# Inputs of a GNN, LSTM and attention block laid out in DRAM by load

## What was changed

x goes to DRAM by stream and batch, the LSTM weights by transfer, as four tensors where there were two. The SBUF tiles, the loads' sizes, their order and their queues are the same, and so is all the work behind them.

```diff
-def graph_block(nc, x_nat, x_t, adj_t, gcn_w, adj_q, wih_t, whh_t, lstm_b, qkv_w, out):
+def graph_block(nc, x_nat, x_t, adj_t, gcn_w, adj_q, wih_t, whh_t, wih_rest, whh_rest, lstm_b, qkv_w, out):
...
             for b in range(SB):
-                sp.dma_start(xn[:, 0, batch_tiles(b)], x_nat[:, 0, batch_tiles(b)]).then_inc(x_nat_in[0][b], 16)
+                sp.dma_start(xn[:, 0, batch_tiles(b)], x_nat[0, b]).then_inc(x_nat_in[0][b], 16)
             sp.dma_start(gcn[:], gcn_w).then_inc(gcn_w_in, 16)
             sp.dma_start(lstm_bias[:], lstm_b).then_inc(lstm_b_in, 16)
-            sp.dma_start(wih[:, 0:SPLIT_P], wih_t[:, 0:SPLIT_P]).then_inc(wih_in, 16)
-            sp.dma_start(whh[:, 0:1], whh_t[:, 0:1]).then_inc(whh_in, 16)
-            sp.dma_start(wih[:, SPLIT_P:], wih_t[:, SPLIT_P:]).then_inc(wih_rest_in, 16)
-            sp.dma_start(whh[:, 1:], whh_t[:, 1:]).then_inc(whh_rest_in, 16)
+            sp.dma_start(wih[:, 0:SPLIT_P], wih_t).then_inc(wih_in, 16)
+            sp.dma_start(whh[:, 0:1], whh_t).then_inc(whh_in, 16)
+            sp.dma_start(wih[:, SPLIT_P:], wih_rest).then_inc(wih_rest_in, 16)
+            sp.dma_start(whh[:, 1:], whh_rest).then_inc(whh_rest_in, 16)
             sp.dma_start(xt[:], x_t).then_inc(x_t_in, 16)
...
             act.dma_start(adjt[:], adj_t).then_inc(adj_t_in, 16)
             for b in range(SB):
-                act.dma_start(xn[:, 1, batch_tiles(b)], x_nat[:, 1, batch_tiles(b)]).then_inc(x_nat_in[1][b], 16)
+                act.dma_start(xn[:, 1, batch_tiles(b)], x_nat[1, b]).then_inc(x_nat_in[1][b], 16)
...
-        "wih_t": gate_weights(L0_gnn_Wih),
-        "whh_t": gate_weights(np.asarray(L0_gnn_Whh)[1:]),
+        "wih_t": gate_weights(np.asarray(L0_gnn_Wih)[0:SPLIT_P]),
+        "whh_t": gate_weights(np.asarray(L0_gnn_Whh)[1:2]),
+        "wih_rest": gate_weights(np.asarray(L0_gnn_Wih)[SPLIT_P:]),
+        "whh_rest": gate_weights(np.asarray(L0_gnn_Whh)[2:]),
...
-            "x_nat": np.ascontiguousarray(mine.reshape(STREAMS, TILES, P, D).transpose(2, 0, 1, 3)),
+            "x_nat": np.ascontiguousarray(mine.reshape(STREAMS, SB, HALF_T, P, D).transpose(0, 1, 3, 2, 4)),
```

More of the change, by code:

```diff
@@ L951 @@
     args = [nc.dram_tensor(name, in_maps[0][name].shape, F32, kind="ExternalInput").ap()
-            for name in ("x_nat", "x_t", "adj_t", "gcn_w", "adj_q", "wih_t", "whh_t", "lstm_b", "qkv_w")]
+            for name in ("x_nat", "x_t", "adj_t", "gcn_w", "adj_q", "wih_t", "whh_t", "wih_rest", "whh_rest", "lstm_b", "qkv_w")]
     args.append(nc.dram_tensor("out", (P, STREAMS, SB, T), F32, kind="ExternalOutput").ap())
```

## The computation

```python
h = relu(layernorm(x))                                  # x [32, 256, 128]
# first block: two graph convolutions, then LSTMs over windows of p = 1..4 rows
h = relu(adj @ (h @ Wg0 + bg0)); h = relu(adj @ (h @ Wg1 + bg1))
for p in range(1, 5):
    wins = h[:, :nw * p].reshape(B * nw, p, H)          # nw = 256 // p
    h[:, p-1::p] = lstm_last(Wih[p-1], Whh[p-1], bih[p-1], bhh[p-1], wins)
x = x + h
# second block: 4 heads of 32, masked by adj == 0
q, k, v = split(relu(layernorm(x)) @ W)
x = x + softmax(q @ k.T / sqrt(32) + where(adj == 0, -inf, 0)) @ v
```

## The kernel as it stood

| what | value |
|---|---|
| time, median of 3 runs | 94.95 us (94.83 to 95.41) |
| the profiled execution's own time | 95.0 us |
| its span on the slowest core | 93.2 us (cores 90.0 to 93.2) |
| PE busy | 81.9 us, 88% |
| VectorE busy | 70.7 us, 76% |
| ScalarE busy | 63.1 us, 68% |
| GpSimd busy | 11.7 us, 13% |
| HBM read | 3.82 MB |
| HBM written | 0.52 MB |
| stretch of the loads | from 0.7 us to about 17 us of the span |
| chain by engine | PE 50%, ACT 23%, DVE 16%, DMA 6% |

### One profiled run, no edit

The page is one execution under the profiler, slowest core; times in us unless marked ns, Lnnn a source line. Parts: engine busy times, 40 slices in busy tenths (PEclk is TensorE's granted clock), DMA queues, the critical chain, the costliest instruction groups (busy, mean ns, idle before and its releaser), DMA issues.

```text
span 93.2 us, 1882 instructions; the slowest of 8 cores (90.0 to 93.2 us)
## 1 busy us (share of the span) xinstructions
PE 81.9 (88%) x611; PEld 67.3 (72%) x611; DVE 70.7 (76%) x260; ACT 63.1 (68%) x203; POOL 11.7 (13%) x21
## 2 busy tenths in 40 slices
PE   4958796979999999999999999999588995999950
PEld 1314594869999899999999999777256874766620
DVE  1029999229699994856989797784999999999980
ACT  0502450248698959977867788372999999999910
POOL 3005499500000000000020000220002000000000
PEclk9999999999999999999999999999999999999999
DMA  1998998000000000000000000000000000001031
GB/s 19 224 201 159 276 418 330 11 0 0 11 0 4 0 0 0 0 7 0 0 0 0 0 0 7 0 0 4 0 0 0 7 4 0 0 0 56 7 106 62
DMA packets 2601, 4.46 MB, mean 48 GB/s; under 512 B 416, under 2 KB 1696, under 8 KB 2592
## 3 DMA queue, kind: packets, MB, share of 16 engines
q1 hardware_dynamic: 2160, 3.82, 14.5%
q10 hardware_dynamic: 432, 0.52, 1.7%
HBM read 3.82 MB, written 0.52 MB: 47 GB/s over the span
## 4 chain that ended last, share of the span: by engine, by line
PE 50%; ACT 23%; DVE 16%; DMA 6%; issue 2%; POOL 1%
ACT probs L695 14%; PE gate_ps L508 11%; PE gate_ps L549 10%; PE gate_ps L505 8%; DMA xn<-x_nat 6%; ACT gate L666 4%; PE work_ps L471 4%; DVE stats L715 2%; PE work_ps L625 2%; PE gate_ps L605 2%; PE gate_ps L523 2%; DVE h_nat L748 2%; PE work_ps L605 2%; ACT probs_t L706 2%; DVE mv L719 1%
## 5 line engine op out<-in xcount | busy, mean ns | idle before, releaser
L666 ACT ACTIVATE gate<-gate_ps,gate_bias 128x128 f32<-128x128 f32 (+2 forms) x78 | 26.4, 412 | 7.4 <-PE gate_ps L549 4.6
L508 PE MATMUL gate_ps<-h_t,wih 128*128 128x128 f32 (+1 forms) x104 | 16.8, 295 | 0.0
L695 ACT ACTIVATE probs<-probs,neg_max 128x256 f32<-128x256 f32 x32 | 15.9, 512 | 0.0
L508 PEld LDWEIGHTS gate_ps<-h_t,wih 128*128 128x128 f32 x104 | 14.7, 189 | 0.4 <-issue 0.2
L549 PE MATMUL gate_ps<-h_step,whh 128*128 128x128 f32 (+1 forms) x80 | 12.7, 294 | 0.0
L549 PEld LDWEIGHTS gate_ps<-h_step,whh 128*128 128x128 f32 x80 | 10.8, 190 | 0.7 <-issue 0.3
L673 ACT ACTIVATE tanh_c<-cell 128x256 f32<-128x256 f32 (+2 forms) x22 | 7.8, 360 | 2.7 <-DVE cell L807 2.0
L408 POOL TENSOR_TENSOR rstd<-veps,minus_half 128x2 f32<-128x2 f32 x4 | 2.8, 690 | 50.1 <-DVE veps L722 50.1
L874 DVE CUSTOM_DVE_ANT_0 probs<-work_ps,mask 128x256 f32<-128x256 f32 x16 | 6.0, 420 | 1.3 <-PE work_ps L593 1.2
L645 ACT ACTIVATE h_nat<-h_nat,rstd 128x128 f32<-128x128 f32 x8 | 2.7, 392 | 6.3 <-POOL rstd L402 5.1
L695 ACT ACTIVATION_READ_ACCUMULATOR probs<-probs,neg_max 128x1 f32 x32 | 6.6, 205 | 0.0
(11 more groups left out here) (143 smaller groups left out, 187.5 us busy)
## 6 DMA issues: line engine op xcount, KB each, us to landing
wih<-wih_t SPq DMA_DIRECT2D x2, 512.0 KB, 9.5
whh<-whh_t SPq DMA_DIRECT2D x1, 512.0 KB, 10.4
xt<-x_t SPq DMA_DIRECT2D x1, 512.0 KB, 10.0
out<-y_t SPq DMA_DIRECT2D x4, 128.0 KB, 1.8
adjt<-adj_t ACTq DMA_DIRECT2D x1, 256.0 KB, 6.0
xn<-x_nat SPq DMA_DIRECT2D x2, 128.0 KB, 5.8
xn<-x_nat ACTq DMA_DIRECT2D x2, 128.0 KB, 6.5
whh<-whh_t SPq DMA_DIRECT2D x1, 256.0 KB, 9.2
```

The costliest lines, as they stand in the source:

```text
L508: last = mm(gate_ps[s][:, part, at:at + n], wih[:, p - 1, g, :], window(s, i), start=first, stop=FIRST[i], skip_group_check=True)
L666: nc.scalar.activation(gate[:, s, i % 2, g, 0:n], gate_ps[s][:, part, at:at + n], ACT.Tanh, bias=gate_bias[:, p - 1, g:g + 1], scale=(1.0 ...
L695: last = nc.scalar.activation(probs[:, s, stage[2], qt, :], probs[:, s, stage[2], qt, :], ACT.Exp, scale=-1.0, bias=neg_max[:, s, b, qt, h ...
```

## Expected

The prediction took the chain through the first x block's load, then VectorE and later other engines, as the bound. Packets gave 0 and DRAM order perhaps 0.3 us; 94.95 less about 0.15 made 94.8 us, range 93.9 to 95.4.

## Measured

Run time went down by 0.59%.

| | before | after |
|---|---|---|
| median of 20 runs | 95.62 us | 94.89 us |
| ratio after/before | | 0.9941 (95%: 0.9913 to 0.9969) |
| the profiled execution's own time | 95.0 us | 94.44 us |
| span of the slowest core | 93.2 us | 92.7 us |
| spans of the other cores | 90.0 to 93.2 us | 92.0 to 92.4 us |

What follows compares the result with a forecast made beforehand.

Steps and rivals of the forecast that it cites:

- the way to a clear gain: At the start: strided 1 KB reads also slow adj, so everything moves up 1.3 us, to 93.6 us; over 1% faster given 0.20.
- the one place where the loads reach the end: The chain runs through the first x block's load, issued at 0.74 us, for 5.64 us, then from 6.41 us through VectorE.
- The weights were said to give nothing: LSTM weight loads: the chain's whole 6% DMA share is the first x block, so weights give nothing however early.
- Stride was said not to be what holds the rate low: Early loads: the rate grows from 173 GB/s (8 to 10 us) to 422 (12 to 14 us) while strided weights still move.
- the same landing time of adj and x: Early loads: contiguous adjt takes 6.0 us to land beside 5.8 us for strided x, used as evidence against stride.
- A cap of 0.4 us: TensorE first uses normalised x at 8.94 us; matmuls waiting for adjt end at 8.53 us, limiting gain unless adjt lands sooner.
- The sum: Whole kernel: removed packets 0, better DRAM order perhaps 0.3 us; 94.95 less about 0.15 gives 94.8 us.
- the arrival of x: First x block's load: better order in DRAM takes perhaps 0.3 us off its 5.64 us.
- The fear of contiguous blocks bunching on fewer parts of memory: All eight cores' blocks bunch, the first lands 1 us later, paid in full: 96.0 us; over 1% slower given 0.10.

## Review

### Why the time fell by 0.6%, and what the prediction had right and wrong

The main cause is the layout of x, and in it the distance of 4 KB between the 1 KB rows that one load reads. With x alone laid out by load the kernel took 0.9895 of the time before (0.984 to 0.9951); with the LSTM weights alone 1.0012 (0.9967 to 1.0057). With x in one tensor as before but its rows 5 KB apart it took 0.9932, the whole change 0.9941. With the four blocks apart but rows still 4 KB apart it took 1.0052. So it is neither the interleaving of the four loads nor the missing contiguity; it is that distance, as far as 4 and 5 KB, the two that were tried, can tell. The Trainium skill, in "DMA: Bandwidth & Descriptors", section "Latency and other measured facts", reports for copies with 16 KiB rows that the rate falls where the rows lie some MiB apart (164 GB/s at 2 MiB, 103 GB/s at 4 MiB), and that 4 KiB of padding or a contiguous layout brings it back. These runs agree with the remedy (with 1 KB of padding the kernel was as fast as with contiguous blocks), and show the loss at 4 KB.

How it reaches the time: VectorE takes up the four blocks of x one after the other, each with a pair of statistics instructions, and the first LSTM matmul follows the third of these pairs by 9.4 or about 10.5 us on nearly every core. In the profiles of kernels with rows 4 KB apart the cores that were late with the first block never came two in a pair of neighbours (0 and 1, 2 and 3, and so on): 16 of 40 cores got it after 5.4 us, and the neighbours of these 16 had it by 4.54 us. With the four blocks apart the late cores moved 68 to 93 GB/s from 2 to 4 us, and their neighbours 179 to 290. What else is in flight on a late core is late too: adj, contiguous, took 4.9 to 6.9 us to land on the 16, and 3.3 to 4.1 us on all but one of the others.

In the kernel before, the neighbours did not get off free. On cores 1, 2 and 5 the first block was late, and on their neighbours 0, 3 and 4 a later one, as these moved only 82 to 95 GB/s from 4 to 6 us. So seven of eight cores reached the third pair at 8.4 to 9.0 us. Now all eight do at 7.7 to 8.5 us, and the kernel's time is that of the slowest core. Spans show the pairs only where the four blocks lay apart: there neighbours' spans differed by 2.1 us on average over the timed runs, and those of other cores by 1.4. In the kernel before it was 1.3 us for neighbours and 1.2 for others, and after the change 0.6 and 0.5: all cores moved closer together. That two cores of a pair read from the same memory is what the Trainium skill says in "HBM Reference", section "Specifications (TRN2)"; the pattern of pairs in the first block's arrival agrees. That the sharing is what makes one of the two late was not tried here.

The forecast of 94.8 us came close to 94.95 less 0.56, or 94.4 us, for reasons that were mostly others than it gave, so its nearness is in good part luck. What happened is what it had set aside as the way to a clear gain: the strided reads of x also slow adj, and the start moves up. The latest first block moved by 1.5 us (6.41 to 4.95 us), about what that way said (1.3 us). But the time fell by 0.56 us and not by 1.3: on the neighbours of the late cores a later block had come in just as late before, and a later block comes in last on every core now.

Point by point:

- The load of the first x block was said to be the one place where the loads reach the end. Partly right. Before, only on cores 1 and 5 did VectorE's third pair of x statistics follow the second back to back (1.26 us). On the other six it came 1.4 to 3.4 us after it: on these a later block of x was the last to matter (VectorE waited 0.3 to 2.0 us for the third block on five of them, and 1.7 us for the second on core 4). After the change VectorE waits 0.2 to 1.5 us for the third block on all eight cores, and the chain goes through it on the slowest. The argument was made from one core's chain, and the cores differ.
- The weights were said to give nothing. Right in time (1.0012). But there is an effect that the prediction had not seen. GpSimd splits wih, the LSTM input weights, and VectorE's small bias instructions, 0.17 us alone, take 1.15 and 0.58 us beside such a split. From the third pair to the first LSTM matmul it is then 10.5 us and not 9.4. Seven of eight cores had that before the change as well, and all eight have it after. With strided weights and the new x it was otherwise: x was early, GpSimd still waited for wih (1.25 us on core 0), and six of eight cores escaped. With the new weights wih's first load lands after 7.7 us on the slowest core, and GpSimd waits for it on none. The intervals of that kernel (0.984 to 0.9951) and of the whole change (0.9913 to 0.9969) overlap, so it is not shown in time that the weights' half takes something back.
- Stride was said not to be what holds the rate low, because it grew to 422 GB/s while strided weights were moving. This step failed. The weights' rows are 2 and 4 KB long and 6 or 8 KB apart, x's are 1 KB long and 4 KB apart; the rate of the one said nothing of the other. Nor did the same landing time of adj and x (6.0 and 5.8 us) speak for the strided layout: it was read on a core where both were late, and adj took 3.4 to 4.1 us on the five cores that were not. When x alone was laid out anew adj took 3.2 to 4.3 us on all eight.
- A cap of 0.4 us was set unless adj landed sooner too, as TensorE's matmuls ahead of the normalised x stand behind those that wait for adj. It did not hold, by its own condition: adj came sooner as well, after 3.9 us where it took 6.0, on the slowest cores. It was also taken at an engine off the chain: on the slowest core before, the chain ran through VectorE from 6.41 to 15.1 us, and TensorE's first matmul with the normalised x was not on it.
- The sum took 0.15 us off; 0.56 us came off, nearly four times as much. The term at fault is the arrival of x, put at 0.3 us with half of it felt: on the slowest core the third pair of statistics moved by 0.5 us (8.94 to 8.47), and the span followed in full by 0.5 us (93.2 to 92.7). The median core's third pair moved by 0.8 us (8.7 to 7.9). These are from one execution each.
- The fear of contiguous blocks bunching on fewer parts of memory found nothing: the first x block was in by 5.0 us on all cores, where it had been up to 6.4 us.

The larger lever next to it: with VectorE's bias sums put ahead of GpSimd's splits the changed kernel took 0.988 of the time before, and with the loads of weights held back until x and adj were in, 0.9792. The second holds two effects: x came sooner (the third pair at 7.8 us at most, where it was 8.5), and wih came so late that seven of eight cores had no collision either (9.4 us from the third pair to the first LSTM matmul). "SBUF — State Buffer" in the Trainium skill, section "Who interferes with whom", says that VectorE's copies and scalar operations can need a port that a GpSimd instruction then holds to its end. The rows agree: on core 0 of the changed kernel VectorE's bias instruction of 1.15 us ended at 12.89 us, 0.03 us behind the GpSimd subtraction that had begun before it.

### What to carry to other kernels

Where a load takes short rows out of a wider tensor, look at the distance between them in DRAM: rows of 1 KB, 4 KB apart, cost 0.6% here, and padding the row to 5 KB gave as much as laying out each load contiguously. Read such a loss from all cores, pair by pair, and from the GB/s of each: a core that moves far less than its neighbour in the same stretch is the sign (68 beside 179 GB/s at worst), and a contiguous load on that core is late too. The DMA share alone does not show it (0.62 to 1.05 on such cores, 0.79 to 0.91 on their neighbours). Trying the hold of later weights is worth a run once the layout is good: it gave 0.9792 here, part of it from a collision that it happened to avoid.

### What the runs showed of the hardware that was not expected

- With the blocks apart and their rows 4 KB apart, the loss falls on one core of a pair: first x block in hand at 7.29, 6.18, 6.45 and 6.21 us on cores 0, 2, 4 and 6, and at 4.37, 3.91, 4.54 and 3.95 us on their neighbours, in one execution. In the kernel before, with the four loads in one tensor, the neighbours of late cores were slow in their turn: 82 to 95 GB/s from 4 to 6 us, beside 171 to 245.
- A VectorE instruction on 128x8 elements took 1.15 us beside a GpSimd subtraction and 0.17 us without it; with it the first LSTM matmul came 1.1 us later (10.5 us behind the third pair, and not 9.4).
- Holding the weights' loads back helped only with the good layout: 0.9792 against 1.0005 with the old one, where one core still had its first x block at 6.43 us.
